# One kernel, a Performer attention layer and a mixture-of-experts layer: the order of the pipeline between them written out in 179 fine steps

## The chip, the cores and the metric

The kernel runs on one core of a Trainium2 chip. The metric is device microseconds of one execution. The engines are TensorE (PE), VectorE (DVE), ScalarE (ACT), GpSimd (POOL) and SyncE (SP, which issues most DMAs); each works through its own instructions strictly in order, and semaphores tie them together.

## What is computed

Two sandwiched layers on x of 4096 rows (2 x 2048) of 128 numbers, cut to what matters:

```python
def _phi(u, omega):
    proj = jnp.einsum('bhsk,mk->bhsm', u, omega)
    sq = 0.5 * jnp.sum(u * u, axis=-1, keepdims=True)
    stab = jnp.max(proj, axis=-1, keepdims=True)
    return jnp.exp(proj - sq - stab) / jnp.sqrt(m) + 1e-06
# attention: pq, pk = phi(q*scale), phi(k*scale); kv = pk^T v; z = sum(pk); out = (pq kv / pq z) @ wo
h = _performer_attn(x, wq, wk, wv, wo, omega)             # 16 heads of 8, 32 features each
x = _layernorm(x + h, ln1_g, ln1_b)
h2 = jax.nn.gelu(x @ w1 + b1, approximate=False) @ w2 + b2   # 128 -> 512 -> 128
x = _layernorm(x + h2, ln2_g, ln2_b)
# the expert layer: a shared expert and the 2 best of 8, 128 -> 512 -> 128 each
shared = silu(x_flat @ shared_w1.T) @ shared_w2.T
top_k_gates, top_k_idx = jax.lax.top_k(x_flat @ gate_w.T, 2)    # softmax of the two
selected = sum over the two of gate * (silu(x @ experts_w1[e]) @ experts_w2[e])
# around both: x = x + _layernorm(layer(_layernorm(x)))
```

## The kernel before

The 4096 rows are eight groups (NG) of four tiles of 128 rows, four groups (GB) a batch. The work has four stages.

**The attention loop** runs over the 32 tiles (`for j in range(2 * NT + 2)`, some 20 to 178 us). Per tile TensorE makes q, k, v and the features, VectorE the maxima and sums (`bias_parts`, L1189 to 1205), ScalarE the exponentials, TensorE the sum KV. In the second half the first batch's attention output is made alongside (`early`). VectorE also splits the experts' first weights into a high and a low fp16 half there (`split`, L1181 and 1183), at turns 4, 5, 9, 13, 15 and 21, 25, 29, 31; all but the first are loaded again from memory into W1S.

**The pipeline** (178 to 382 us) takes the eight groups through 29 stages, `STAGGER` 2 stages apart, each engine's program being the same double loop over steps and groups: for groups 4 to 7 the attention output (`num_den`, `turn_den`, `recip`, `spread_recip`, `turn_recip`, `divide`, `attn_out`, `res1`), then for each group norm1, its turn on TensorE, the up products (L804), gelu (L1021), the down products (L811), the residual add R2 (L1311), three normalizations with their statistics (L1113, L1117), roots on GpSimd (`rstd`, L445 and 449; `neg_mean`, L519 and 522) and scaling on ScalarE (L996); GpSimd multiplies and adds the second gain and bias (`affine`, L499 and 501) and makes the residual X (L538). The last norm goes to PL, is turned on TensorE, gives the gate logits (L823), the two best experts and each row's slot (the DVE part at stages 17 and 19); then GpSimd scatters the rows to their expert's list in memory, eight indirect DMAs a group (L505). The shared expert follows at stage 23: up (L611 to 613), silu (L1041), down (L857), and its result is copied and stored to memory (`sh`).

**The expert blocks** (387 to 520 us) take 38 blocks of 256 rows: load, turn, up, silu, down, gate, scatter back. The shared results are loaded behind the eighth block's load. **The tail** loads the routed results, adds, normalizes and stores.

## Time and profile before

| | us |
|---|---|
| median of 3 runs (lowest, highest) | 568.81 (568.45, 570.71) |
| the profiled execution, its own time | 568.62 |
| its span, first to last instruction | 566.9 |
| TensorE's mean granted clock, of full speed | 0.915 |

The profiled execution's own time is its span and what lies around it. TensorE is at 90% or more in most of the forty slices of the attention loop and of the expert blocks, and between 10% and 90% in the pipeline; its granted clock falls there too. A row of the profile names the line (L12 is line 12 of the kernel), the engine, the operation, the tile written and read, and the count.

### The profile page before, as it was taken

How to read it: one execution, taken by the hardware profiler on the slowest of the kernel's cores; microseconds unless marked ns; L12 is line 12 of the kernel's file. 1: busy time of each engine (PE TensorE's matmuls, PEld its weight loads, DVE VectorE, ACT ScalarE, POOL GpSimd, SP SyncE). 2: the span in 40 equal slices, each digit the busy share in tenths (PEclk: the TensorE clock that was granted, in tenths of full speed). 3: DMA queues.
4: the chain of work that ended last, by engine and by line, in shares of the span. 5: the costliest groups of instructions: out<-in, count | busy, mean ns of one | idle time of the engine just before them, and what ended most of it. 6: DMA issues, size and time to landing. Idle time of an engine off the chain costs nothing.

```text
span 566.9 us, 10616 instructions
## 1 busy us (share of the span) xinstructions
PE 450.2 (79%) x3392; PEld 351.9 (62%) x3392; DVE 298.1 (53%) x1258; ACT 263.7 (47%) x540; POOL 271.8 (48%) x408
## 2 busy tenths in 40 slices
PE   4699999999997999869841767996999999996000
PEld 2467776766764666548620545785999999996000
DVE  5788776857856357799636245401223322332372
ACT  3554555455445455655562244533544554452152
POOL 7300000101000146666888887770666666667592
PEclk9899999999999999997977778997999999999555
DMA  8930000000000000000000112445423222321721
GB/s 279 303 132 20 20 23 16 2 1 1 1 2 1 0 1 2 0 2 1 30 29 20 40 53 67 138 138 159 156 77 87 86 77 77 89 63 42 294 83 74
DMA packets 23221, 38.09 MB, mean 67 GB/s; under 512 B 4384, under 2 KB 14880, under 8 KB 22912
## 3 DMA queue, kind: packets, MB, share of 16 engines
q1 hardware_dynamic: 13248, 23.78, 13.5%
q0 software_dynamic: 4544, 9.45, 5.0%
q10 hardware_dynamic: 5376, 4.20, 2.2%
q8 instruction: 29, 0.48, 0.3%
q14 instruction: 24, 0.20, 0.1%
HBM read 21.74 MB, written 15.66 MB: 66 GB/s over the span
## 4 chain that ended last, share of the span: by engine, by line
PE 56%; POOL 23%; DVE 9%; issue 6%; DMA 3%; ACT 2%; SPq 0%; POOLq 0%; DVEq 0%; ACTq 0%
POOL xs L505 11%; PE pQKV L895 6%; PE pPQ L895 6%; PE pF L611 3%; PE pKV L688 3%; PE pF L613 3%; PE pF L612 3%; PE pQKV L811 3%; PE pPK L611 3%; PE pPK L612 2%; PE pPK L613 2%; POOL rs L449 2%; PE pPK L804 2%; PE pF L717 2%; DVE st L1113 2%
## 5 line engine op out<-in xcount | busy, mean ns | idle before, releaser
L578 POOL DMA_INDIRECT ys<-MID,PQT x78 | 75.7, 971 | 29.5 <-issue 29.2
L445 POOL TENSOR_TENSOR ve<-mv,eps 128x4 f32<-128x4 f32 x40 | 8.0, 201 | 165.1 <-DVE mv L1117 164.9
L505 POOL DMA_INDIRECT xs<-PL,SLOT x64 | 62.9, 983 | 19.1 <-issue 18.5
L449 POOL TENSOR_TENSOR rs<-ve,halves 128x4 f32<-128x4 f32 x40 | 40.7, 1018 | 3.1
L611 PE MATMUL pPK<-XFH,E1H 128*128 128x512 f16 x32 | 13.9, 433 | 32.5 <-ACT MID L1041 17.4
L895 PE MATMUL pQKV<-E,HT 128*128 x320 | 39.0, 275 | 0.0
L895 PEld LDWEIGHTS pQKV<-E,HT 128*128 128x128 f32 x320 | 37.3, 192 | 0.2
L895 PE MATMUL pPQ<-E,HT 128*128 x304 | 37.0, 275 | 0.0
L895 PEld LDWEIGHTS pPQ<-E,HT 128*128 128x128 f32 x304 | 35.4, 192 | 0.2
L1424 DVE TENSOR_SCALAR MID<-pQKV,PQT 128x128 f32<-128x128 f32 x40 | 12.2, 346 | 43.9 <-PE pQKV L895 43.9
L1189 DVE TENSOR_REDUCE MX<-pPK 128x16 f32<-128x512 f32 x32 | 21.8, 681 | 25.6 <-PE pPK L613 25.6
L811 PE MATMUL pQKV<-w_s,HT 128*128 128x128 f32 x256 | 32.8, 290 | 2.2 <-DVE MID L1311 1.8
L1424 DVE TENSOR_SCALAR MID<-pPQ,PQT 128x128 f32<-128x128 f32 x38 | 11.6, 346 | 43.0 <-PE pPQ L895 43.0
L804 PE MATMUL pPK<-ATX,w_s 128*128 128x512 f32 x64 | 31.5, 615 | 2.8 <-ACT ATX L1016 2.0
L811 PEld LDWEIGHTS pQKV<-w_s,HT 128*128 128x128 f32 x256 | 31.5, 204 | 2.5 <-DVE MID L1311 1.9
L1021 ACT ACTIVATE HT<-pPK,cols_s 128x512 f32<-128x512 f32 x32 | 21.9, 688 | 20.5 <-PE pPK L804 19.9
L1073 ACT ACTIVATE HT<-pF,wunscale 128x512 f32<-128x512 f32 x40 | 25.7, 687 | 8.2 <-PE pF L613 8.2
L935 ACT ACTIVATE PK<-pPK 128x512 f32<-128x512 f32 x32 | 19.2, 600 | 20.5 <-PE pPK L671 20.5
L611 PEld LDWEIGHTS pPK<-XFH,E1H 128*128 128x128 f16 x32 | 3.6, 113 | 39.5 <-ACT MID L1041 19.3
L942 ACT ACTIVATE PQT<-pF 128x512 f32<-128x512 f32 x32 | 19.2, 599 | 19.2 <-PE pF L711 19.2
L1073 ACT ACTIVATE HT<-pPK,wunscale 128x512 f32<-128x512 f32 x38 | 24.4, 687 | 5.0 <-PE pPK L613 4.9
L996 ACT ACTIVATE MID<-MID,nm,rs 128x128 f32<-128x128 f32 x64 | 25.7, 480 | 0.5 <-POOL nm L522 0.4
(258 smaller groups left out, 1275.8 us busy)
## 6 DMA issues: line engine op xcount, KB each, us to landing
PQT<-xs SPq DMA_DIRECT2D x39, 132.0 KB, 2.2
PQT<-in_ew1T SPq DMA_DIRECT2D x1, 2304.0 KB, 10.0
E<-in_ew2T SPq DMA_DIRECT2D x1, 2304.0 KB, 12.0
X<-in_x SPq DMA_DIRECT2D x8, 256.0 KB, 5.9
HT<-in_ew1T SPq DMA_DIRECT2D x8, 256.0 KB, 6.1
sh<-PK ACTq DMA_DIRECT2D x8, 256.0 KB, 2.6
PQT<-sh SPq DMA_DIRECT2D x8, 256.0 KB
PQT<-ys SPq DMA_DIRECT2D x4, 512.0 KB, 5.9
```

What stands on the lines that cost most here:

```text
L449: eng.tensor_tensor(rs[:, j, g, :], ve[:, j, g, :], halves[:], ALU.pow).then_inc(s_rs[j], 1)
L505: eng.indirect_dma_start(xs, bass.IndirectOffsetOnAxis(SLOT[:, g, t, a:a + 1], 0), PL[:, g, t, a, :], None).then_inc(s_scat[g], 16)
L578: eng.indirect_dma_start(ys, bass.IndirectOffsetOnAxis(XS[q][:, t, ID_AT:ID_AT + 1].bitcast(U32), 0), Y[q][:, t, :], None).then_inc(s_ysc[ ...
L611: nc.tensor.matmul(o, a[0], b_[0], start=True, stop=False)
L612: nc.tensor.matmul(o, a[0], b_[1], start=False, stop=False)
L613: return nc.tensor.matmul(o, a[1], b_[0], start=False, stop=stop)
L804: nc.tensor.matmul(pPK[c % 2][:], w1_s[:, c * P:(c + 1) * P], X1T, start=True, stop=True).then_inc(s_up, 1)
L811: m = nc.tensor.matmul(pQKV[:, t * P:(t + 1) * P], HT[:, c, t * P:(t + 1) * P], w2_s[:, c, :], start=(c == 0), stop=(c == FC - 1))
L895: m = nc.tensor.matmul(outs[k % 2][:, t * P:(t + 1) * P], h[:, c, t * P:(t + 1) * P], w[c], start=(c == 0), stop=(c == EC - 1))
L996: s = A(NY[n % 2][:, t * D:(t + 1) * D], src[:, t * D:(t + 1) * D], ACT.Identity, scale=rs[:, j, g, t:t + 1], bias=nm[:, j - 2, g, t:t + 1])
L1073: A(HT[:, k % 2 * 2 + h, :], banks[k % 2 * 2 + h][:], ACT.Silu, scale=wunscale[:]).then_inc(s_si, 1)
L1424: s = v.tensor_scalar(Y[q][:, t, :], (pQKV, pPQ)[k % 2][:, t * P:(t + 1) * P], XS[q][:, t, GATE_AT:GATE_AT + 1], None, ALU.mult)
```

## The change

- The pipeline is written in 179 steps, groups 17 steps apart; each piece of a group has a step k of its own on each engine. The attention of groups 4 to 7 (`attend`) has steps of its own, six behind. The shared expert comes in ten places (`SHARED`), each in two halves three steps apart: half of a down, half of an up.
- VectorE takes gain, bias (`affine_stats3`) and the residual X (`add_stats4`) from GpSimd. The residual into the second norm is added by TensorE in pQKV, by four identity products of X2T, which ScalarE writes from the turned N1 with the first gain and both biases; the products and sums for it on VectorE and R2 go.
- Routing products and logits go to pKV; shared up uses pF, shared down pPQ. The shared results stay in SUM on chip; `sh`, its stores and loads go.
- Expert weights 4 to 8 are split from EW1 at turns 5 to 9, 1 to 3 from W1S at turns 11, 13 and 15; five loads go. The turn of KV of the second batch moves ahead of the last features.
- Second buffers: NUM for groups 5 and 7, XFH and XFL of groups 4 to 7 in XN.

```diff
-        STAGGER, FIRST, STAGES = 2, 5, 29
-        SHARED = 23
-        def pipeline(stage):
-            for step in range(STAGGER * (NG - 1) + STAGES - FIRST):
+        STAGGER = 17
+        LATE, PACE, STEPS = 6, 3, 179
+        SHARED = [81, 105, 115, 132, 139, 144, 157, 163, 169, 175]
+        def pipeline(attend, stage, shared):
+            for s in range(STEPS):
                 for n in range(NG):
-                    if 0 <= step - STAGGER * n + FIRST < STAGES:
-                        stage(n, n % GB, step - STAGGER * n + FIRST)
+                    stage(n, s - STAGGER * n)
+                for n in range(GB, NG):
+                    attend(n, s - STAGGER * (n - GB) - LATE)
+                for m in range(NG + 2):
+                    for h in range(2):
+                        if s == SHARED[m] + h * PACE:
+                            shared(m, h)
+        num_buf = lambda n: NUMS[n % 2] if n >= GB else NUM[:]
+        recip_bank = lambda n: pPQ if n >= GB else pF[1]
+        wo_bank = lambda n: pPQ if n >= GB else pF[0]
...
-            for b in range(B):
-                for m in range(E // B):
-                    if b == 0:
-                        sp.wait_ge(s_batch, 1)
-                    else:
-                        sp.wait_ge(s_el, m + 2)
-                    w = ew1T[:, bass.ds(b * (E // B) + m + 1, 1), :].rearrange("p e h -> p (e h)")
-                    sp.dma_start(W1S[:, m, :], w).then_inc(s_stage[m], 16)
...
-                if k == UNROLL - 1:
-                    for h in range(2):
-                        sp.wait_ge(s_shst[h], 16 * (NG // 2))
-                    for n in range(NG):
-                        sp.dma_start(SUM[n], sh[n]).then_inc(s_shl, 16)
...
+            def attend(n, k):
+                if k == 11:
+                    rstd(1, n)
+            def stage(n, k):
+                if k == 15:
+                    rstd(2, n)
+                    neg_mean(2, n)
+                if k == 27:
+                    rstd(3, n)
+                    neg_mean(3, n)
+                if k == 30:
+                    rstd(4, n)
+                if k == 31 and n == NG - 1:
+                    pool.wait_ge(s_num, 2 * NG)
+                    zero_rows(FIL, 3, [[BW, E], [1, 2]], RESULTS, 2)
+                if 45 <= k < 45 + 3 * T and (k - 45) % 3 == 0:
+                    send(n, (k - 45) // 3)
+            pipeline(attend, stage, lambda m, h: None)
...
+            def down(n):
+                pe.wait_ge(s_x1t, 2 * n + 2)
+                wait(pe, s_no[2], n)
+                for t in range(T):
+                    nc.tensor.matmul(pQKV[:, t * P:(t + 1) * P], X2T[:, t * P:(t + 1) * P], ident[:],
+                                     start=(t == 0), stop=False, skip_group_check=True)
+                pe.wait_ge(s_ge, (n + 1) * FC)
+                for t in range(T):
+                    for c in range(FC):
+                        m = nc.tensor.matmul(pQKV[:, t * P:(t + 1) * P], HT[:, c, t * P:(t + 1) * P], w2_s[:, c, :],
+                                             start=False, stop=(t == T - 1 and c == FC - 1), skip_group_check=True)
+                m.then_inc(s_dn, 1)
...
+            def shared_up(m, h):
+                pe.wait_ge(s_xfl, m + 1)
+                for c in (2 * h, 2 * h + 1):
+                    pe.wait_ge(*((s_ss1, m * EC + c - 1) if m * EC + c >= 2 else (s_r1, NG)))
+                    three(pF[c % 2][:], [v[:, 0, c * P:(c + 1) * P] for v in (E1H, E1L)],
+                          [XFHS[m], XFLS[m]]).then_inc(s_su, 1)
+            def shared_down(m, h):
+                if h == 0:
+                    pe.wait_ge(*((s_sh, m) if m else (s_r1, NG)))
+                    pe.wait_ge(s_w2, 16)
+                    pe.wait_ge(s_ss1, (m + 1) * EC)
+                for t in (2 * h, 2 * h + 1):
+                    for c in range(EC):
+                        s = nc.tensor.matmul(pPQ[:, t * P:(t + 1) * P], HS[m % 2][c][:, t * P:(t + 1) * P],
+                                             E2[:, 0, c, :], start=(c == 0), stop=(c == EC - 1))
+                if h:
+                    s.then_inc(s_sd, 1)
+            def shared(m, h):
+                if 1 <= m <= NG:
+                    shared_down(m - 1, h)
+                if 0 <= m < NG:
+                    shared_up(m, h)
...
+                if j == 2 * NT + 1:
+                    turn_kv(1)
...
+            def attend(n, k):
+                if k == 0:
                     num_den(n)
-                if k == 1 and n >= GB:
+                if k == 1:
                     turn_den(n)
-                if k == 2 and n >= GB:
+                if k == 5:
                     turn_recip(n)
-                if k == 3 and n >= GB:
-                    pe.wait_ge(s_r1, n)
-                    attn_out(n, pPQ)
-                if k == 5:
-                    pe.wait_ge(s_no[1], n + 1)
-                    wait(pe, s_x1t, n)
-                    turn(pT, lambda t: N1[:, t * P:(t + 1) * P]).then_inc(s_nT, 1)
                 if k == 7:
-                    pe.wait_ge(s_x1t, n + 1)
+                    attn_out(n)
+            def stage(n, k):
+                if k == 0:
+                    turn_n1(n)
+                if k == 2:
                     for c in range(FC):
-                        if n * FC + c >= 2:
-                            pe.wait_ge(s_ge, n * FC + c - 1)
-                        nc.tensor.matmul(pPK[c % 2][:], w1_s[:, c * P:(c + 1) * P], X1T,
-                                         start=True, stop=True).then_inc(s_up, 1)
+                        up(n, c)
                 if k == 8:
...
+                    down(n)
+                if k == 31:
+                    turn_xf(n)
+                if k == 36:
+                    logits(n)
+                if k == 41:
+                    count_rows(n)
+            pipeline(attend, stage, shared)
...
+            def x1_turned(n):
+                wait(act, s_up, n * FC)
+                act.wait_ge(s_nT, n + 1)
+                A(X1T, pT[:], ACT.Identity, scale=cols_s[:, 0:1], bias=cols_s[:, 1:2]).then_inc(s_x1t, 1)
+                wait(act, s_dn, n)
+                A(X2T, pT[:], ACT.Identity, scale=cols_s[:, 0:1], bias=b12[:]).then_inc(s_x1t, 1)
...
+            def attend(n, k):
+                if k == 0:
                     copy_nums(n)
+                if k == 8:
                     spread_recip(n)
...
+            def stage(n, k):
+                if k == 0:
+                    x1_turned(n)
+                if k == 2:
                     for c in range(FC):
...
+                        gelu(n, c)
                 if k == 17:
...
+                    norm2(n)
+                if k == 23:
+                    norm3(n)
+                if k == 32:
+                    copy_row(n)
+                if k == 33:
+                    xf_turned(n)
+                if k == 40:
+                    tanh_gap(n)
+            def shared(m, h):
+                if 2 <= m <= NG + 1 and h == 0:
+                    shared_out(m - 2)
+                if 0 <= m < NG:
+                    silu(m, h)
+            pipeline(attend, stage, shared)
...
+            def affine_stats3(n):
+                dve.wait_ge(s_no[2], n + 1)
+                y = NY[n % 2].rearrange("p (t d) -> p t d", t=T)
+                v.tensor_tensor(y, y, rows_s[:, 0, :].unsqueeze(1).to_broadcast([P, T, D]), ALU.mult).then_inc(s_n2g, 1)
+                dve.wait_ge(s_n2g, n + 1)
+                v.tensor_tensor(y, y, rows_s[:, 1, :].unsqueeze(1).to_broadcast([P, T, D]), ALU.add).then_inc(s_y2, 1)
+                hold(s_y2, n + 1, at=3)
+                stats(3, n, NY[n % 2])
+            def add_stats4(n):
+                dve.wait_ge(s_no[3], n + 1)
+                v.tensor_tensor(row(X, n), row(X, n), NY[n % 2], ALU.add).then_inc(s_x1, 1)
+                hold(s_x1, n + 1, at=4)
+                stats(4, n, row(X, n))
...
+                    if T < j <= 2 * T + 1:
+                        split(j - 1, EW1[:, (j - 1) * HID:j * HID])
...
+                    if j in (11, 13, 15):
+                        m = (j - 11) // 2
+                        dve.wait_ge(s_stage[m], 16)
+                        hold(s_stage[m], 16, at=0)
+                        split(m + 1, W1S[:, m, :])
...
+            def attend(n, k):
+                if k == 4:
+                    recip(n)
...
                     divide(n)
...
+                if k == 7:
                     res1(n, pPQ)
...
+            def stage(n, k):
+                if k == 1:
+                    norm1(n)
                 if k == 13:
...
+                    stats2(n)
                 if k == 19:
...
+                    affine_stats3(n)
+                if k == 25:
+                    add_stats4(n)
+                if k == 28:
+                    norm4(n)
+                if k == 34:
+                    xf_lo(n)
+                if k == 38:
+                    choose(n)
+                if k == 41:
+                    place(n)
+            pipeline(attend, stage, lambda m, h: None)
```

The functions that the steps call hold what the stages before held (the removed stage bodies are left out above; their operations are the same but for what the list names).

## Rows read from the trace of the kernel before

**Rows 1.** The page: span; busy us of each engine (share) xinstructions.

```profile
span 566.9 us, 10616 instructions
...
PE 450.2 (79%) x3392; PEld 351.9 (62%) x3392; DVE 298.1 (53%) x1258; ACT 263.7 (47%) x540; POOL 271.8 (48%) x408
```

**Rows 2.** The page: chain that ended last, shares by line.

```profile
POOL xs L505 11%; PE pQKV L895 6%; PE pPQ L895 6%; PE pF L611 3%; PE pKV L688 3%; PE pF L613 3%; PE pF L612 3%; PE pQKV L811 3%; PE pPK L611 3%; PE pPK L612 2%; PE pPK L613 2%; POOL rs L449 2%; PE pPK L804 2%; PE pF L717 2%; DVE st L1113 2%
```

**Rows 3.** Stretches: length, busy us by engine, TensorE's clock, DMA share, GB/s.

```profile
218.00:232.00 14.00, 12.88 (x89) 8.80 (x88) 9.74 (x51) 8.98 (x18) 8.70 (x15) 1.00 0.01 2
310.00:331.00 21.00, 10.08 (x64) 7.54 (x64) 8.29 (x64) 9.10 (x21) 17.03 (x23) 0.74 0.09 31
```

**Rows 4.** GpSimd, 264 to 382 us: busy, mean ns | idle before; L505's min/median/max.

```profile
L505 POOL DMA_INDIRECT xs<-PL,SLOT x64 | 62.9, 983 | 19.1 <-issue 18.5 <-DVE SLOT L1365 0.6
L449 POOL TENSOR_TENSOR rs<-ve,halves 128x4 f32<-128x4 f32 x12 | 12.4, 1031 | 0.9
L538 POOL TENSOR_TENSOR X<-X,MID 128x512 f32<-128x512 f32 x4 | 5.1, 1282 | 0.1
L505 POOL DMA_INDIRECT xs<-PL,SLOT x64: 954/958/1835, 269.8 to 381.2; - x64
```

**Rows 5.** By shape, 200 to 340 us: busy us, mean ns | idle before.

```profile
L996 ACT ACTIVATE MID<-MID,nm,rs 128x128 f32<-128x128 f32 x60 | 24.1, 480 | 0.5 <-POOL nm L522 0.4
...
L1113 DVE BATCH_NORM_STATS2 st<-MID 128x6 f32<-128x128 f32 x60 | 13.0, 279 | 6.2 <-issue 5.9
...
L1117 DVE BATCH_NORM_AGGREGATE mv<-st 128x2 f32<-128x6 f32 x108 | 10.1, 156 | 1.2
...
L1124 DVE TENSOR_SCALAR PL<-X,mv,rs 128x128 f32<-128x128 f32 x28 | 7.7, 338 | 9.3 <-POOL rs L449 9.3
```

**Rows 6.** Timeline, one group: start us, us, engine line op.

```profile
203.78 3.95 PE L804 MATMUL pPK<-ATX,w_s 128*128 128x512 f32 x8
...
205.00 1.49 ACT L1021 ACTIVATE HT<-pPK,cols_s 128x512 f32<-128x512 f32 x2 [4.95 <-PE pPK L804]
...
209.08 1.06 PE L724 MATMUL pF<-headpick,DEN 128*128 128x16 f32 x8
...
210.00 3.82 PE L811 MATMUL pQKV<-w_s,HT 128*128 128x128 f32 x32
...
213.65 1.06 PE L731 MATMUL pF<-ident,RDX 128*128 128x128 f32 x8
...
214.80 0.69 DVE L1237 TENSOR_TENSOR ATX<-pF,NUM 128x512 f32<-128x512 f32 x1 [0.79 <-issue]
```

**Rows 7.** Timeline and stretch at TensorE's lower clock, 253 to 262 us.

```profile
253.60 1.11 PE L618 MATMUL pT<-ident,MID 128*128 128x128 f32 x4 [3.70 <-DVE MID L1124]
...
260.00:262.00 2.00, 2.00 (x12) 2.00 (x11) 1.88 (x20) 0.20 (x1) 1.84 (x4) 0.50 0.00 0
```

**Rows 8.** Silu's line: count, ns min/median/max, first and last start.

```profile
L1041 ACT ACTIVATE HT<-pPK,wunscale x16: 671/687/688, 292.3 to 368.9; 128x512 f32<-128x512 f32 x16
...
L1041 ACT ACT_TABLE_LOAD  x1: 1283/1283/1283, 291.0 to 291.0; - x1
```

**Rows 9.** Timeline, attention loop on VectorE: two plain turns, one split.

```profile
46.04 0.68 DVE L1189 TENSOR_REDUCE MX<-pPK 128x16 f32<-128x512 f32 x1
...
49.49 0.69 DVE L1189 TENSOR_REDUCE MX<-pPK 128x16 f32<-128x512 f32 x1 [0.56 <-PE pPK L613]
...
168.45 0.48 DVE L1181 TENSOR_SCALAR E1H<-HT,wscale 128x512 f16<-128x512 f32 x1
...
168.97 0.75 DVE L1183 SCALAR_TENSOR_TENSOR E1L<-HT,wscale,E1H 128x512 f16<-128x512 f32 x1
```

**Rows 10.** Timeline: the first group's turn of N1.

```profile
178.28 0.63 PE L618 MATMUL pT<-ident,MID 128*128 128x128 f32 x4 [1.70 <-DVE MID L1124]
```

**Rows 11.** Timeline: the last scatter and the first product of the expert blocks.

```profile
381.22 0.96 POOL L505 DMA_INDIRECT xs<-PL,SLOT  x1 [0.30 <-issue]
...
387.29 0.66 PE L877 MATMUL pT<-ident,PQT 128*128 128x128 f32 x2 [3.79 <-DMA PQT<-xs]
```

469 lines of the change are left out of this document (202 added, 267 removed).

## The prediction

> **What bounds the kernel now.** I read the page's head first [rows 1]: a span of 566.9 us in which no engine is busy throughout, TensorE 79%. A share like that is an average over stages, so the chain that ended last comes next, by line [rows 2]: its largest share is GpSimd's row scatter (L505, 11%, 62 us, which is all 64 of them), ahead of TensorE's lines with 6% and less. The table of stretches [rows 3] then shows two halves. While the first groups pass, 218 to 232 us, one group takes about 14 us and TensorE is busy 12.9 of 14 us. Later, 310 to 331 us, GpSimd is busy 17.0 of 21 us (the rest is the 0.3 us of issue per scatter), TensorE 10.1 of 21, at a mean clock of 0.74. So the pipeline is TensorE-bound for some 85 us and GpSimd-bound for the 118 us from 264 us to the last scatter, which ends at 381.22 + 0.96 = 382.2 us [rows 11]. Before it lies the attention loop (to about 178 us), behind it the expert blocks and the tail, which the change hardly touches. Whatever the change is worth is: when does the last scatter end?
>
> **GpSimd.** A group now costs it eight scatters of 0.98 + 0.3 us = 10.2, three root steps of 0.2 + 1.03 us (with gaps 3.9), the negated means 1.0 and three additions or products over a whole tile of 1.28 us each = 3.8 [rows 4]. The change moves those three to VectorE: GpSimd falls from about 19 to 15 us a group, 8 x 3.8 = 31 us less in all, and is never the bound again unless groups follow faster than 15 us. It is the right thing to remove; the question is what is late next. VectorE takes the three over at about 0.69 us each (L1237 [rows 6] is nearly the same shape) and drops three such operations of its own (two of the gain and bias on XN, one residual add). So VectorE's sum stays near 14 us a group, 3.3 more for one with attention.
>
> **TensorE.** It gains four identity products per group (X2T into pQKV), a quarter of the 16 products of the down projection at 3.65 us net, so 0.9 us each, 7 us in all. ScalarE gains one 0.76 us copy a group.
>
> **The order is now the bound.** Engines work in the order of the 179 steps, and groups are 17 steps apart. I walked one period, from one group's turn of N1 on TensorE (step 17n) to the next, with start-to-start times of the rows. For a period that also carries attention of group n+4 the chain is:
> - turn of N1 and its scaled copy to the first up product 1.5; four up products 3.95, the last gelu ends 0.7 behind them [rows 6]
> - ScalarE then runs the tanh and the third norm of group n-1, four times 0.48 with overlaps = 1.8 [rows 5], and only then the copy of DEN, 0.8: both stand ahead of it in step 6
> - TensorE's turn of DEN 0.9, then the down projection with the identity products 0.9 + 3.65, and only behind it (step 11) the turn of the reciprocal, 1.15 to the division [rows 6]
> - VectorE, one behind the other: division 0.7, statistics of the down result 1.3 (four times 0.28, four times 0.16, with overlaps and waits), first residual 0.7 (taken as the division's) with statistics 1.3, XFL of group n-1 0.7 (again), norm1 of group n+1, four times 0.34 with overlaps, 1.05 [rows 5, 6], which releases TensorE.
>
> Sum 21.2 us, of which TensorE works about 15.7 and stands idle 3.6 in one piece at the end. The kernel before passes such a group in about 14 us [rows 3], but pays later. The first period lacks group n-1 and loads a table: 19.9. So four attention periods take 19.9 + 3 x 21.2 = 83.5 us.
>
> The periods without attention: in the fifth, norm3 of the previous group ends 8.1 us in, its addition and statistics 10.2, GpSimd's root 11.6 (behind the first scatter pair), norm4 12.7, statistics 14.0, XFL and norm1 16.4. In the sixth the same with a table load and norm2 a little late, 17.4. In the seventh the shared expert comes in twice (SHARED 105 and 115): four pieces of 1.85 down and 1.3 up are 12.6 us more TensorE work, and the placement of group 4 and all that follows it waits behind the first two: 24.7. From the last group's turn to its last scatter: its own chain is interleaved with eight more shared pieces before the turn of XF (36 us in), routing ends 44.4 us in, four scatter pairs 10.6: 55.1.
>
> Sum: 83.5 + 16.4 + 17.4 + 24.7 + 55.1 = 197.1 us from the first turn to the last scatter's end. Now it is 382.2 - 178.3 = 203.9 [rows 10, 11]. **Gain 6.8 us** at full clock.
>
> **What the attention loop pays.** Expert weights 4 to 8 are split at loop turns 5 to 9, so that 6, 7, 8 and 11 get a split that they didn't have, and turns 21, 25, 29 and 31 lose theirs. One split is 0.48 + 0.75 = 1.23 us of VectorE [rows 9]. A plain turn takes 3.45 us with 2.7 us of VectorE work in it and at most about 0.56 us of waiting [rows 9], so three splits in a row don't fit: 3.7 less 1.1 of slack in turns 7 and 8, less about 1 in the long turn 9, plus about 0.5 in turn 11, gives **+2 us** (between 0, if TensorE's queued work covers it, and 4.9, all four exposed). What the late turns gain I take as 0: TensorE is their bound. The turn of KV is now ahead of the last features and waits there some 2 us for VectorE's masking; but before, the first turn of N1 stood waiting 1.7 us behind it [rows 10], so +0.2.
>
> **The clock.** Before, a hole of 3.70 us ahead of 253.6 us left TensorE at its lower level (1.2 GHz) until 262 us [rows 7]; a hole of 1.70 us ahead of 178.3 us did not, its four turns took 0.63 us in place of 1.11 [rows 10]. The new holes, 3.6 us in each of four periods, are nearest to the first. A drop costs 2 us (if the clock returns within 4 to 5 us of work) to 4.5. I take it in about two thirds of the four periods and once more in the sixth: **+6 us**, between 0 and 20. The Trainium skill's page TensorE: Matmul & The Clock Gate (Part 1) says that the throttled state is the default and activity releases it; by that rule, the trace agrees with it, holes of this kind speak against this change.
>
> **Tables.** Silu starts at step 81 and gelu still runs at 87, 104 and 121. A load is 1.28 us, and silu's line has one now [rows 8]; gelu and silu alternate, so there are five from silu's first instead of one: 5.1 us of ScalarE, of which my walk has 1.7 on the path and the rest in waits for TensorE. If silu's table holds gelu too, it is 1.7 less. The Trainium skill's page ScalarE: Activation LUTs (Table sets) gives the rule to batch calls by set, and 2.66 us for a switch with its drain; the rows show 1.28 us from 291.0 us and the next activation right behind it, at 292.3. By the page's price the path would have about 1.7 more.
>
> **The shared results** stay on chip. 2 MB of stores and 2 MB of loads go; the loads stood behind the eighth block load on SP's queue, and TensorE was busy through, so this gives nothing but perhaps 1 us at the first blocks: **-1**. The time from the last scatter to the first block product, 387.29 - 382.2 = 5.1 us [rows 11], stays: placement and the filler memset are done 10 us ahead of the last scatter.
>
> **Total** against the profiled execution, 568.6 us (its span 566.9 and 1.7 around it; the median of the runs, 568.8, is as good as the same): 568.6 - 6.8 + 2 + 0.2 + 6 - 1 = 569.0. Small waits that a walk leaves out add some: I give **569.5 us**.
>
> **Rivals.**
> - The holes are there but the clock holds. For it: the holes are a little shorter than the one that ended at the low level. Against it: they are much nearer to that one than to the one that did not. Time 569.5 - 6 = 563.5, faster.
> - Slower: GpSimd's root for norm3 sits behind the last scatter pair of the group two back. In my walk it ends at 6.35 us of the period and is wanted at 6.5. A first scatter can take 1.83 instead of 0.98 us (the largest of its 64 [rows 4]), and any slip of TensorE's routing shifts all four pairs. From the point where it ends later than the last gelu, each microsecond goes through norm3, the copy of DEN, the turn of DEN and the down projection into every period. With 2 us in six periods: 569.5 + 12 = 581.5.
> - The change does what it says: pieces lie so that no engine waits for an order, and 17 steps cost what TensorE needs, about 17 us a group. Then 7 x 17 + 55 = 174 instead of 197 and no holes: 569.5 - 23 - 6 = 540.5; half of that, 555, is as near as I'd go. Against it: the four operations of VectorE in a row above are in the listed order, and so is the turn of the reciprocal behind down.
> - The split costs nothing and tables are shared: 569.5 - 2 - 1.7 = 566. This stays with the forecast.
>
> **How the numbers follow.** Forecast 0.38 (563 to 576 is its own range), clock holds 0.20, GpSimd's slip 0.24, full flow or half of it 0.18. About 0.5%, 2.8 us, is what a measurement of this kernel can tell from no change: 566.0 to 571.7. Of the forecast's 0.38, some 0.06 lie below, 0.22 within, 0.10 above; a little of the clock case is within. Faster 0.39, same 0.26, slower 0.35. The range goes to half of the full-flow case and to the slip case: 554 to 583.
>
> **What the profile after would show.** Right: the up products of successive groups (now about 14 us apart) start about 20, 21, 21, 21 us apart, then 16 to 18, then about 25; TensorE's longest idle of a period ends at VectorE's norm of N1; the clock row dips in the first 85 us of the pipeline; GpSimd is out of the chain but for the last scatters; five table loads from silu's first on. Wrong: up products closer than 18 us in the attention periods; TensorE waiting for ScalarE's copy of DEN for more than 2 us (the slip); first turn of N1 later than 184 us or earlier than 178; the last scatter more than 10 us away from 383.

## The result and the profile after

The changed kernel takes 581.64 us at the median (579.17 to 585.40) against 568.99 us (568.44 to 571.01) for the kernel before on the same chip: a ratio of 1.0218, 95% interval 1.0190 to 1.0247. The ratio is that of the means, which lie 12.4 us apart (the medians 12.65). Its profiled execution took 581.07 us, 12.1 us of span more than before. The page after (its span, the engines, and the chain that ended last by line, which answer to [rows 1, 2]):

```profile
span 579.0 us, 10704 instructions
...
PE 470.0 (81%) x3456; PEld 365.3 (63%) x3456; DVE 296.5 (51%) x1245; ACT 272.6 (47%) x552; POOL 246.1 (42%) x384
...
PE pPK L763 7%; PE pQKV L927 6%; PE pPQ L927 6%; PE pF L611 4%; PE pPQ L822 4%; PE pF L613 3%; PE pF L612 3%; PE pQKV L775 3%; PE pKV L688 3%; PE pPK L611 3%; PE pPK L612 3%; PE pPK L613 3%; POOL xs L507 2%; PE pF L724 2%; PE pT L618 2%
```

GpSimd is relieved as intended: 25.7 us less work (31 forecast), and the row scatter falls from the first place of the chain (11%) to 2%. In its place stands L763, the up products of the pipeline: 32 products, each of them two records. They are the same products as before, and yet they cost 12.9 us more (section 5 of the two pages, before, then after; busy us, mean ns):

```profile
L804 PE MATMUL pPK<-ATX,w_s 128*128 128x512 f32 x64 | 31.5, 615 | 2.8 <-ACT ATX L1016 2.0
...
L763 PE MATMUL pPK<-ATX,w_s 128*128 128x512 f32 x64 | 44.4, 846 | 5.5 <-ACT ATX L997 2.7
```

The timeline on TensorE shows why. These are turns of N1 (pT from MID), which open each group's period, and the up products behind them; the brackets hold the idle time before and who ended it:

```profile
178.06 0.60 PE L618 MATMUL pT<-ident,MID 128*128 128x128 f32 x4
...
197.79 1.12 PE L618 MATMUL pT<-ident,MID 128*128 128x128 f32 x4 [3.11 <-DVE MID L1180]
199.83 5.65 PE L763 MATMUL pPK<-ATX,w_s 128*128 128x512 f32 x8 [0.93 <-ACT ATX L997]
...
244.06 0.98 PE L618 MATMUL pT<-ident,MID 128*128 128x128 f32 x4 [3.34 <-DVE MID L1180]
246.40 5.99 PE L763 MATMUL pPK<-ATX,w_s 128*128 128x512 f32 x8
...
267.67 0.71 PE L618 MATMUL pT<-ident,MID 128*128 128x128 f32 x4 [3.34 <-DVE MID L1180]
269.75 6.26 PE L763 MATMUL pPK<-ATX,w_s 128*128 128x512 f32 x8
...
287.58 0.66 PE L618 MATMUL pT<-ident,MID 128*128 128x128 f32 x4 [1.69 <-DVE MID L1180]
...
308.08 1.11 PE L618 MATMUL pT<-ident,MID 128*128 128x128 f32 x4 [2.98 <-DVE MID L1180]
...
334.90 0.66 PE L618 MATMUL pT<-ident,MID 128*128 128x128 f32 x4 [0.51 <-DVE MID L1180]
```

Five of the seven periods end with one hole of 3.0 to 3.3 us that VectorE's norm1 ends, and behind it the four up products take 5.65 to 6.3 us instead of 3.95 [rows 6]. The fifth period ends with a hole of 1.69 us, and its up products take 6.6 us too (3.78 and 2.82, in two pieces); behind the last, of 0.51 us, they run at full speed. Two stretches in the view by windows (columns as in [rows 3]) give the granted clock around two of the holes, where 1.00 is the upper of the two levels and 0.50 the lower:

```profile
244.00:253.00 9.00, 8.94 (x28) 4.80 (x32) 4.67 (x35) 4.08 (x6) 6.06 (x9) 0.62 0.09 30
...
289.00:295.00 6.00, 5.37 (x8) 2.18 (x8) 4.37 (x34) 3.57 (x5) 4.29 (x7) 0.50 0.12 38
```

In both, TensorE is busy nearly throughout and yet runs at the lower level for most of the time. The end of the pipeline, against [rows 11]:

```profile
393.33 0.96 POOL L507 DMA_INDIRECT xs<-PL,SLOT  x1 [0.31 <-issue]
```

From the first turn to the end of the last scatter now takes 394.29 - 178.06 = 216.2 us, against 203.9 before. The first turn of N1 starts 0.2 us earlier, and from the last scatter to the end of the span it is 184.7 us in both kernels. So the whole loss of 12.1 us of span lies in the pipeline. The periods, turn to turn, against the walk of the prediction:

| period | 1 | 2 | 3 | 4 | 5 | 6 | 7 | last turn to last scatter | sum |
|---|---|---|---|---|---|---|---|---|---|
| walked | 19.9 | 21.2 | 21.2 | 21.2 | 16.4 | 17.4 | 24.7 | 55.1 | 197.1 |
| after | 19.7 | 22.8 | 23.5 | 23.6 | 19.9 | 20.5 | 26.8 | 59.4 | 216.2 |
| after_again | 19.7 | 22.6 | 25.1 | 24.1 | 18.8 | 18.7 | 27.2 | 59.4 | 215.6 |
| fill_holes (below) | 19.7 | 20.7 | 22.5 | 23.1 | 17.2 | 18.5 | 25.1 | 60.0 | 206.8 |

The walk is at full clock; the prediction added 6 us for the clock in all. after_again is the changed kernel once more, in a later set of runs: the same program differs by up to 1.8 us in a single period from one execution to the next and by 0.6 us in the sum, so only the sum, or several periods that agree, can carry a small difference.

### The profile page after: what moved, and what is told of

It is laid out like the page before. It is cut to its first block, busy times and chain, and to the rows that moved or that the text cites. A ratio compares the mean times of both kernels' runs of the same rounds, so it can differ in the third digit from the quotient of the medians.

```text
span 579.0 us, 10704 instructions
## 1 busy us (share of the span) xinstructions
PE 470.0 (81%) x3456; PEld 365.3 (63%) x3456; DVE 296.5 (51%) x1245; ACT 272.6 (47%) x552; POOL 246.1 (42%) x384
## 4 chain that ended last, share of the span: by engine, by line
PE 69%; ACT 8%; DVE 8%; POOL 7%; issue 4%; DMA 2%; SPq 0%; POOLq 0%; DVEq 0%; ACTq 0%
PE pPK L763 7%; PE pQKV L927 6%; PE pPQ L927 6%; PE pF L611 4%; PE pPQ L822 4%; PE pF L613 3%; PE pF L612 3%; PE pQKV L775 3%; PE pKV L688 3%; PE pPK L611 3%; PE pPK L612 3%; PE pPK L613 3%; POOL xs L507 2%; PE pF L724 2%; PE pT L618 2%
## 5 line engine op out<-in xcount | busy, mean ns | idle before, releaser
L507 POOL DMA_INDIRECT xs<-PL,SLOT x64 | 64.1, 1001 | 18.0 <-issue 18.0
L763 PE MATMUL pPK<-ATX,w_s 128*128 128x512 f32 x64 | 44.4, 846 | 5.5 <-ACT ATX L997 2.7
L440 POOL TENSOR_TENSOR held<-halves 128x1 f32<-128x1 f32 x47 | 10.1, 215 | 70.8 <-DVE SLOT L1384 42.0
L1248 DVE TENSOR_REDUCE MX<-pPK 128x16 f32<-128x512 f32 x32 | 21.8, 680 | 26.5 <-PE pPK L613 26.4
L763 PEld LDWEIGHTS pPK<-ATX,w_s 128*128 128x128 f32 x64 | 15.9, 269 | 28.5 <-issue 23.8
L775 PE MATMUL pQKV<-w_s,HT 128*128 128x128 f32 x256 | 29.9, 275 | 0.0
L1129 ACT ACTIVATE HT<-pF,wunscale 128x512 f32<-128x512 f32 x40 | 25.7, 687 | 7.5 <-PE pF L613 7.5
L775 PEld LDWEIGHTS pQKV<-w_s,HT 128*128 128x128 f32 x256 | 29.2, 192 | 0.0
L975 ACT ACTIVATE PQT<-pF 128x512 f32<-128x512 f32 x32 | 19.2, 599 | 21.2 <-PE pF L710 21.2
L1251 DVE TENSOR_REDUCE MX<-pPQ 128x16 f32<-128x512 f32 x32 | 22.0, 687 | 4.5 <-PE pPQ L613 2.5
```

Of the source, the lines that this page charges most:

```text
L507: eng.indirect_dma_start(xs, bass.IndirectOffsetOnAxis(SLOT[:, g, t, a:a + 1], 0), PL[:, g, t, a, :], None).then_inc(s_scat[g], 16)
L763: nc.tensor.matmul(pPK[c % 2][:], w1_s[:, c * P:(c + 1) * P], X1T, start=True, stop=True).then_inc(s_up, 1)
L775: m = nc.tensor.matmul(pQKV[:, t * P:(t + 1) * P], HT[:, c, t * P:(t + 1) * P], w2_s[:, c, :], start=False, stop=(t == T - 1 and c == FC - ...
L1129: A(HT[:, k % 2 * 2 + h, :], banks[k % 2 * 2 + h][:], ACT.Silu, scale=wunscale[:]).then_inc(s_si, 1)
```

## The experiments

Ratios are to the kernel before, run on the same chip. Its median was 567.51 us beside fill_holes, norm1_early, silu_for_gelu and before_moved, 570.47 beside den_first, roots_first, early_filled and all_orders, 569.58 beside after_again, shared_later and back_on_gpsimd, and 570.00 beside orders_only. after, all_orders, orders_only and shared_later ran ten times, the others four. The "stretch" is from the first turn of N1 to the end of the last scatter in the profiled execution.

| kernel | median us | ratio (95%) | stretch us | mean clock |
|---|---|---|---|---|
| before | 568.99 | 1 | 203.9 | 0.915 |
| after | 581.64 | 1.0218 (1.0190 to 1.0247) | 216.2 | 0.914 |
| after_again | 580.53 | 1.0209 (1.0160 to 1.0257) | 215.6 | 0.925 |
| silu_for_gelu | 579.72 | 1.0225 (1.0164 to 1.0286) | 213.3 | 0.914 |
| fill_holes | 574.11 | 1.0106 (1.0039 to 1.0172) | 206.8 | 0.939 |
| norm1_early | 576.42 | 1.0169 (1.0100 to 1.0237) | 210.4 | 0.922 |
| den_first | 579.59 | 1.0176 (1.0151 to 1.0202) | 213.4 | 0.919 |
| roots_first | 584.26 | 1.0240 (1.0202 to 1.0277) | 219.6 | 0.912 |
| early_filled | 575.22 | 1.0092 (1.0069 to 1.0116) | 206.4 | 0.937 |
| orders_only | 568.54 | 0.9972 (0.9953 to 0.9990) | 203.8 | 0.923 |
| all_orders | 567.14 | 0.9954 (0.9928 to 0.9981) | 200.2 | 0.936 |
| shared_later | 573.49 | 1.0055 (1.0029 to 1.0080) | 203.8 | 0.934 |
| back_on_gpsimd | 588.99 | 1.0336 (1.0277 to 1.0396) | 226.6 | 0.906 |
| before_moved | 561.57 | 0.9873 (0.9819 to 0.9927) | 198.5 | 0.913 |

**The theory** behind the first set: the written order leaves one hole per period on TensorE, ended by norm1, and the clock that each hole costs is dearer than forecast. Rivals: GpSimd's roots behind the scatters, and the table loads.

### fill_holes: the order kept, TensorE kept busy

```diff
             def turn_n1(n):
-                pe.wait_ge(s_no[1], n + 1)
                 if n:
                     pe.wait_ge(s_x1t, 2 * n)
+                    fill(pT, (0, 3, 3, 3, 3, 2, 2, 0)[n])   # products whose result nothing reads
...
+                pe.wait_ge(s_no[1], n + 1)
...
             def turn_xf(n):
+                fill(pKV, 2 if n in (4, 5) else 0)
```

> The changed kernel with idle holes of TensorE filled: products of w1 with itself go into the bank that is about to be overwritten, three of 0.97 us ahead of the turn of N1 of groups 1 to 4, two for groups 5 and 6, two ahead of the turn of XF of groups 4 and 5. Nothing is moved and no wait is taken away. My theory (holes of the order, and the clock falls in them, seven times): the clock stays at 2.4 GHz, up products take 3.95 instead of 5.6 to 6.3 us, each of six periods is 2 to 2.5 us shorter, 581.6 - 13 = 568.5 us. Rival (the clock costs little, since the slow products hide behind ScalarE's and VectorE's work): 580 to 583 us.

Measured 574.11 us, ratio 1.0106: 1.1 points, some 6 us, below the changed kernel, by adding work. Timeline and windows on TensorE, as above:

```profile
242.61 0.66 PE L618 MATMUL pT<-ident,MID 128*128 128x128 f32 x4 [0.77 <-DVE MID L1186]
244.19 4.01 PE L768 MATMUL pPK<-ATX,w_s 128*128 128x512 f32 x8
```

```profile
242.00:251.00 9.00, 7.53 (x44) 3.37 (x44) 6.01 (x43) 6.17 (x13) 6.31 (x9) 1.00 0.09 30
```

The up products are back at 4.0 us and the clock at 1.00, so the cost of the clock behind the holes is shown: 9.4 us of the stretch in the profiled executions (216.2 to 206.8), some 6 us by the ratios. The two agree: outside the stretch the profiled execution of fill_holes is 3.3 us longer (366.1 against 362.8 us), 1.6 of them ahead of the first turn and 1.6 between the last scatter and the first product of the expert blocks, where TensorE waits for the load. It fell short of the expected 13 us; one reason is that what comes next is late: in this period the scatter pair that ends at 247.6 stands ahead of the root for norm3, and norm3 is then in the chain (chain of waits, start us, us, what):

```profile
246.59 0.96 POOL xs L507
247.86 1.05 POOL rs L451
...
249.90 1.25 ACT MID L1018 x3
251.14 0.58 ACT DEN L990
...
251.77 1.06 PE pF L731 x8
```

That is the start of the slip that the prediction names, and it shows only once the lower clock no longer hides it: in the changed kernel's fourth period the chain holds no piece of GpSimd at all. Behind the turn of DEN the order is as walked.

### silu_for_gelu: no table changes

```diff
-                A(HT[:, c, :], pPK[c % 2][:], ACT.Gelu, bias=cols_s[:, 2 + c:3 + c]).then_inc(s_ge, 1)
+                A(HT[:, c, :], pPK[c % 2][:], ACT.Silu, bias=cols_s[:, 2 + c:3 + c]).then_inc(s_ge, 1)
```

> The changed kernel with silu in gelu's place in the feed-forward layer, so that one activation table serves the pipeline and the loads between gelu and silu go (it computes another function there, and its row choices differ). My theory: six of ScalarE's table loads of 1.28 us go, of which about 2 us in all were on the path: 579 to 580 us. Rival (the alternation of the tables is what made the kernel slower): 8 us or more, 573 us or less.

Ratio 1.0225, that of the changed kernel, and 579.72 us, within the 579 to 580 that were expected. In the changed kernel there are three loads at silu's line and, from silu's first on, two more at gelu's:

```profile
L1044 ACT ACT_TABLE_LOAD  x3: 1283/1283/1283, 278.4 to 349.8; - x3
```

The interval, 1.0164 to 1.0286, excludes the rival's 8 us, so the tables are out as the cause of the 12 us. But it is too wide to tell whether the loads cost nothing or the forecast's 1.7 us: the chain of the changed kernel holds three of the five (at 291.57, 338.45 and 349.80 us), and the stretch without them is 2.3 to 2.9 us shorter, the tail 1.2 us (58.2 against 59.4 in both executions of the changed kernel).

### norm1_early, den_first, roots_first: one order each

```diff
 norm1_early, VectorE and ScalarE:
-                if k == 1:
+                if k == (-5 if n else 1):
                     norm1(n)
...
-                if k == 0:
+                if k == (-1 if n else 0):
                     x1_turned(n)
 den_first, ScalarE, attend:
-                if k == 0:
+                if k == -1:
                     copy_nums(n)
 roots_first, GpSimd:
-                if k == 27:
+                if k == 19:
                     rstd(3, n)
                     neg_mean(3, n)
-                if k == 30:
+                if k == 27:
                     rstd(4, n)
```

> The changed kernel with two pieces of each group but the first put earlier: VectorE's norm1 goes from step 1 to step -5, ahead of the previous group's down statistics and of the residual of the attention, and ScalarE's copies of the turned N1 from step 0 to step -1, ahead of norm2. My theory (TensorE waits at the end of each period for a queue order, not for data): the hole of 3.1 to 3.3 us ahead of the turn of N1 goes in groups 1 to 4, the up products start 2 to 3 us earlier in a period, and with the hole goes the drop of the clock, another 2 us: 4 us in each of five to six periods, 581.6 - 22 = 560 us (555 to 568). Rival (the period is set by the chain through norm3, the copy of DEN and the down products, whatever comes before): not more than 3 us in all, 578 to 582.

> The changed kernel with one piece moved: ScalarE's copies of DEN and NUM (attention of group n+4) go from step 0 to step -1 of the attention, so that they stand ahead of the tanh and of the third norm of the groups before. My theory (ScalarE's order delays TensorE's turn of DEN by some 1.0 to 1.4 us in groups 1 to 3, and norm3 is 1.3 us later in exchange, which nobody waits for there): 3 to 5 us less than the changed kernel, about 577 us. Rival (the wait only moves, since the place and the residual on VectorE wait for the tanh and norm3, and the reciprocal stands behind them): no change, 580 to 582 us.

> The changed kernel with GpSimd's order changed: the root for norm3 goes from step 27 to 19, ahead of the last scatter of the group two back, the root for norm4 from 30 to 27, ahead of the first scatter. My theory (GpSimd is hardly on the path: norm3 was held by 0.5 us in a period, norm4 by 1 us in the periods without attention): 2 to 4 us less, 578 us. Rival (GpSimd's queue is what shifts every period, 2 us each): 12 us less, 570 us.

None did what was hoped: 1.0169, 1.0176 and 1.0240 against 1.0218, and none is clear of the changed kernel's interval (22, 3 to 5 and 2 to 4 us less had been expected). The second and third leave the last link as it was, so the same hole stands ahead of the turn of N1 (den_first, then roots_first):

```profile
268.42 1.11 PE L618 MATMUL pT<-ident,MID 128*128 128x128 f32 x4 [2.98 <-DVE MID L1180]
```

```profile
267.44 0.90 PE L618 MATMUL pT<-ident,MID 128*128 128x128 f32 x4 [3.27 <-DVE MID L1180]
```

norm1_early closes that hole and opens two others inside the period, and the clock falls as before (TensorE's timeline):

```profile
236.06 0.60 PE L618 MATMUL pT<-ident,MID 128*128 128x128 f32 x4
238.57 1.12 PE L788 MATMUL pKV<-gwT_s,SQ 128*128 128x8 f32 x8 [1.90 <-DVE XFL L1339]
239.54 5.53 PE L763 MATMUL pPK<-ATX,w_s 128*128 128x512 f32 x8
...
249.21 1.56 PE L731 MATMUL pF<-headpick,DEN 128*128 128x16 f32 x8 [1.99 <-ACT DEN L984]
...
252.45 5.63 PE L775 MATMUL pQKV<-w_s,HT 128*128 128x128 f32 x32
```

The copy of DEN is late because it stands behind norm3 on ScalarE, and norm3 waits for the negated mean, which stands behind the root on GpSimd (ScalarE's timeline):

```profile
246.94 1.65 ACT L1012 ACTIVATE MID<-MID,nm,rs 128x128 f32<-128x128 f32 x4 [1.05 <-POOL nm L524]
248.49 0.67 ACT L984 ACTIVATE DEN<-pF,DSN 128x512 f32<-128x512 f32 x1
```

This period takes 25.2 us, more than in the changed kernel (23.6 and 24.1 in its two executions). That the roots alone give nothing speaks against GpSimd's slip as the cause of the 12 us.

### early_filled, all_orders, orders_only: together, with and without filling

early_filled is norm1_early with dead products ahead of the turn of DEN (one) and of the logits (two); all_orders adds den_first and roots_first to it; orders_only is all_orders without the dead products.

```diff
             def turn_den(n):
+                if n >= GB:
+                    pe.wait_ge(s_r1, n)
+                    fill(pPQ, 1)
...
             def logits(n):
+                if n + 2 < NG:
+                    pe.wait_ge(s_ge, (n + 2) * FC)
+                    fill(pPK[0], 2)
```

> norm1_early with TensorE's remaining holes filled: two products of 0.97 us ahead of the logits, one ahead of the turn of DEN. My theory (order and clock are two causes that add): the clock stays at 2.4 GHz through the attention periods, 6 us less than norm1_early, 570 us (567 to 573). Rival (the clock is no cost once the order is better, the products then only take TensorE's time): 576 to 580 us.

> The four together: norm1 and the turned copies early, the copy of DEN first, the roots ahead of the scatters, TensorE's holes filled. My theory (the slowdown is made of queue orders and of the clock that follows from them): 565 us (560 to 570), the kernel before or better. Rival (one chain through all engines sets the period and each change only shows the next wait): 572 us or more.

> all_orders without its dead products on TensorE: norm1 and the copy of X1T early, the copy of NUM and DEN early, the roots for norm3 and norm4 early, and nothing that fills the holes. Theory (orders and filling are worth their own sums): the filling was worth 4.4 us in early_filled against norm1_early, so this is 4 to 5 us over all_orders, a ratio of 1.001 to 1.006 to the kernel before, with up products of 5.6 to 6.2 us behind some of the holes. Rival (with all orders in place TensorE's holes are too short to cost its clock, so the filling is dead work): the same as all_orders or less, a ratio of 0.990 to 0.996. Other rival (orders only widen the holes when nothing fills them, which is why den_first and roots_first gave nothing): a ratio of 1.010 to 1.020, like norm1_early.

| | holes not filled | filled |
|---|---|---|
| norm1 early only | 1.0169 | 1.0092 |
| all three orders | 0.9972 | 0.9954 |

With norm1 early, the two other orders are worth 2.0 points, 11 us; alone, they were worth 0.4 points and less than nothing. Filling is worth 0.8 points with norm1 early alone, where the up products of groups 2, 3, 5 and 6 took 5.4 to 5.8 us, and 0.2 points, which is within the noise, with all three orders. early_filled, at 575.2 us, lay between its theory (567 to 573) and its rival (576 to 580); all_orders, at 567.1, was as expected (560 to 570). A period of orders_only on TensorE shows where the late link went:

```profile
235.24 1.06 PE L618 MATMUL pT<-ident,MID 128*128 128x128 f32 x4
237.50 1.85 PE L788 MATMUL pKV<-gwT_s,SQ 128*128 128x8 f32 x8 [1.20 <-DVE XFL L1339]
239.20 6.02 PE L763 MATMUL pPK<-ATX,w_s 128*128 128x512 f32 x8
...
247.22 1.04 PE L731 MATMUL pF<-headpick,DEN 128*128 128x16 f32 x8
```

The turn of DEN waits for nothing, and 22.0 us pass to the next turn instead of 25.2. The clock still falls: the up products of groups 3 to 6 take 5.4 to 6.0 us here, and 3.9 to 4.0 in all_orders. That is 7 us of TensorE's busy time, and yet it is worth 3.6 us in the stretch of the profiled executions and 1 us by the ratios. The theory for orders_only, that the filling is worth its 4.4 us here too, missed: it is worth about 1 us, and its ratio lies just above the range of the first rival. With the orders right, nearly the whole gain is in the orders; with the orders as written, filling alone gave 1.1 points.

### back_on_gpsimd, before_moved: the moved operations by themselves

```diff
 back_on_gpsimd, against the changed kernel, GpSimd:
+                if k == 18:
+                    affine(n, s_no[2], NY[n % 2], NY[n % 2], rows_s[:, 0, :], rows_s[:, 1, :], s_n2g, s_y2)
                 if k == 27:
                     rstd(3, n)
                     neg_mean(3, n)
+                    pool.wait_ge(s_no[3], n + 1)
+                    eng.tensor_tensor(row(X, n), row(X, n), NY[n % 2], ALU.add).then_inc(s_x1, 1)
 before_moved, against the kernel before, VectorE (and the same taken from GpSimd):
                 if k == 11:
+                    dve.wait_ge(s_no[2], n + 1)
+                    y = NY[n % 2].rearrange("p (t d) -> p t d", t=T)
+                    v.tensor_tensor(y, y, rows_s[:, 3, :].unsqueeze(1).to_broadcast([P, T, D]), ALU.mult).then_inc(s_n2g, 1)
+                    dve.wait_ge(s_n2g, n + 1)
+                    v.tensor_tensor(y, y, rows_s[:, 4, :].unsqueeze(1).to_broadcast([P, T, D]), ALU.add).then_inc(s_y2, 1)
...
+                    v.tensor_tensor(row(X, n), row(X, n), NY[n % 2], ALU.add).then_inc(s_x1, 1)
```

> The changed kernel with one part undone: the products with the gain and the bias and the residual X of every group go back from VectorE to GpSimd, in their old places of the chain; everything else stays. Theory (the change gave GpSimd room that the pipeline needs; before_moved took 7 us off by this alone): GpSimd's queue in each period is fuller by the 1.9 us that it was relieved of, roots and scatters come later, and the time is 3 to 8 us over that of the changed kernel, a ratio of about 1.03. Rival (in the pipeline TensorE and its clock set the periods, so that what GpSimd was relieved of is worth nothing there, and VectorE's relief even helps): the same as the changed kernel or less, a ratio of 1.015 to 1.022.

> The kernel before, in its old order of 29 stages, with only the three whole-tile operations of a group (second gain, second bias, residual X) moved from GpSimd to VectorE. My theory (GpSimd's sum sets the old pipeline from 264 us on, and removing work from it is worth what it says if the order stays): GpSimd's 21 us per group fall to 17, but its work starts some 3 us later for VectorE's load: 569.0 - 13 = 556 us (550 to 562). Rival (taking work from GpSimd gives nothing since VectorE, busy 17 of 18 us at 246 to 264 us, becomes the bound): 566 to 573 us.

> The changed kernel as it is, on the same chip as the two others, so that they can be compared with it directly. Both theories: a ratio of 1.02 to the kernel before, with the turns of N1 about 23.5 us apart from the second to the fifth.

Moving the three operations to VectorE in the old order gives 0.9873, 7 us faster than before, and this is the fastest kernel of all that ran: it beats both. The 7 us are about half of the 13 us that had been expected. Undoing the move in the changed kernel costs 1.3 points (1.0336 against 1.0209 in one set), 7 us, as expected. So the move is worth the same in both orders within the intervals (about 0.5 points for the one and 0.8 for the other), and what is left of the change, 1.0336, costs some 19 us by itself. GpSimd's busy time in one period, back_on_gpsimd:

```profile
270.00:291.00 21.00, 17.91 (x84) 11.47 (x84) 9.14 (x67) 10.84 (x18) 16.82 (x24) 0.76 0.08 26
```

16.8 of 21 us, where the fifth period of the changed kernel had 13.5 of 20. The walk had put GpSimd's sum far below the period, and yet its relief counts. Against after_again the stretch is 11.0 us longer: nothing in the first four periods together (0.7 us less), 2.6 us in each of the fifth and the sixth, where scatters and roots stand in the chain and each operation ahead of them is paid, and 6.5 us behind the last turn of N1 (65.9 against 59.4), more than in both together. In before_moved GpSimd's scatter is still first in the chain of the pipeline (chain of 180 to 377 us, by line):

```profile
by line: POOL xs L505 31.2%; issue 14.8%; PE pQKV L805 7.5%; PE pPK L798 6.7%; POOL rs L449 5.8%; DVE st L1107 4.9%; DVE mv L1111 2.6%; PE pF L711 1.9%; PE pF L718 1.9%; DVE MID L1118 1.5%; DVE MID L1313 1.4%; PE pPQ L733 1.4%; DVE ATX L123
```

### shared_later

```diff
-        SHARED = [81, 105, 115, 132, 139, 144, 157, 163, 169, 175]
+        SHARED = [81, 109, 116, 132, 139, 153, 160, 166, 172, 178]
```

> The kernel of all_orders, with the pieces of the shared expert given out at steps 81, 109, 116, 132, 139, 153, 160, 166, 172 and 178, so that more of them lie behind the count of the fifth group and behind the last group's turns, where TensorE still waits. Theory (holes that clock and queues make): the seventh period, 26.2 us between the copies of X1T in all_orders, and the stretch from the last of them to the last scatter, 62.5 us, shorten by 2 to 6 us together, for a ratio of about 0.985 to 0.99 to the kernel before. Rival (the end is bound by TensorE's sum and by the tail's own chain, wherever the shared pieces lie): the time of all_orders again, a ratio of 0.993 to 0.998.

A miss for both: 1.0055 against 0.9954 for all_orders, 6 us slower by the medians. In the profiled executions 3.6 us of it lie in the stretch, and 2.8 between the last scatter and the first product of the expert blocks (8.8 us against 6.0 in all_orders): TensorE is still at the last pieces of the shared expert then, until 392.8 us, and the first product then waits for the copy of their result. The seventh period and the tail took 28.6 and 65.6 us instead of 26.4 and 64.2. So the places of the shared expert matter, and these later ones are worse; which of the ten does it was not tried.

## Why the prediction was right and wrong

The range, 554 to 583, held 581.64 us. The likeliest case, 569.5 us and "the same within 0.5%", did not: the kernel is slower by 2.2%. That the range held, by 1.4 us, is luck: its upper end came from the case of GpSimd's slip, which is not what happened. Of the signs of being wrong one came true, the last scatter at 394.3 us, 11.3 us from 383 where 10 were allowed; TensorE's waits for the copy of DEN stayed under 2 us. Point by point:

**What bounds it before, and GpSimd's relief: right.** GpSimd left the chain (11% to 2%), and the move by itself is worth 7 us (before_moved). The question "what is late next" had the right answer, norm1 behind VectorE's row of operations.

**The walk of the attention periods: right.** The four periods with attention were walked at 83.5 us; with the holes filled they took 86.0. Between the turn of DEN and the next turn of N1 each link agrees. In the changed kernel's fourth period (chain of waits; start us, us, what):

```profile
255.37 1.06 PE pF L731 x8
...
261.99 0.70 DVE ATX L1296
...
265.94 0.57 DVE XFL L1339
266.52 1.10 DVE MID L1180 x4
```

Turn of DEN to division 6.6 us (walked 0.9 + 4.55 + 1.15 = 6.6); division to the turn of N1 5.7 us (walked 5.75).

**The clock: the term that was mis-sized.** The step said: a drop in about two thirds of the four periods and once more in the sixth, +6 us, out of 0 to 20. In fact the up products of all of groups 1 to 6 (counted from 0) ran at the lower level for the most part, at a cost of 1.7 to 2.7 us each. By the up products that is 1.7 + 1.8 + 2.0 + 2.3 + 2.7 + 2.4 = 12.9 us, of which fill_holes gave back 9.4 in the stretch. So it is the number of drops that was wrong, six for three or four, and not the price of one (12.9 / 6 = 2.15 us of TensorE's time, 9.4 / 6 = 1.6 us in the stretch, 2 us in the forecast). The forecast was also short of its own working: two thirds of four drops and one more are 3.7, which at 2 us are 7.3 us and not 6. The reason that I took two thirds was that the new holes, 3.6 us, lay near the one of 3.70 us [rows 7] and far from the one of 1.70 us that had cost nothing [rows 10]. The second part of that does not hold: see the last section. The sentence from the Trainium skill that spoke against this change (TensorE: Matmul & The Clock Gate, Part 1: throttled by default, released by activity) weighed more than I gave it; the trace agrees with it.

**The periods without attention and the tail: walked too short.** In fill_holes periods 5 to 7 took 60.8 us against 58.5 walked, and the tail 60.0 against 55.1. After, the tail's 59.4 us are 37.6 to the last turn of XF (walked 36), and 48.8 to the end of routing (walked 44.4). Two waits are plain there: the last logits wait 2.65 us for XFL, and the last group's tanh stands behind two silus, whose products ran at the lower clock (0.50 from 378 to 380 us; the timeline on TensorE, then the chain):

```profile
375.74 1.03 PE L788 MATMUL pKV<-gwT_s,SQ 128*128 128x8 f32 x8 [2.65 <-DVE XN L1339]
```

```profile
381.05 0.69 ACT MID L1044
...
382.32 0.10 ACT TH L1037
```

In the fifth period the chain after the up products is tanh, placement, two scatters, a root, two scatters, a root, the negated mean, norm2's scaling, and only then the copy of X1T (chain of waits):

```profile
276.74 0.10 ACT TH L1037
...
278.89 1.12 POOL xs L507
...
288.57 0.80 ACT ATX L997
```

The walk had there norm3 and one root behind the first scatter pair, 16.4 us in all.

**The splits: +2 us, measured 1.5, and hidden in the sum.** The first turn of N1 came at 178.06 us, 0.2 us earlier than before, which looks like no cost. But VectorE's first maximum of a turn of the loop tells otherwise: the same two turns, ahead of the added splits and behind them, first in the kernel before, then after:

```profile
42.59 0.69 DVE L1189 TENSOR_REDUCE MX<-pPK 128x16 f32<-128x512 f32 x1
...
66.26 0.69 DVE L1189 TENSOR_REDUCE MX<-pPK 128x16 f32<-128x512 f32 x1 [0.56 <-PE pPK L613]
```

```profile
41.10 0.69 DVE L1248 TENSOR_REDUCE MX<-pPK 128x16 f32<-128x512 f32 x1
...
66.24 0.68 DVE L1248 TENSOR_REDUCE MX<-pPK 128x16 f32<-128x512 f32 x1
```

These are turns 6 and 12. The loop was 1.5 us ahead and lost all of it (23.67 us between the two before, 25.14 after; after_again lost 1.4). Turn by turn it went much as the prediction had it: 0.8, 0.6 and 1.0 us lost in turns 6 to 8, 1.4 won back in the long turn 9, 0.5 lost in turn 11. What hid it is the start of the loop, which varies by 1.4 us among the executions of the changed kernel and its variants. Behind these turns only 0.2 us were gained.

**The tables: five loads, right in number; their cost, 1.7 us on the path, neither shown nor refuted:** silu_for_gelu's ratio is too coarse for it, its stretch is 2.3 to 2.9 us shorter. **The shared results: -1, measured 0.** From the last scatter to the end it is 184.7 us in both profiled executions (182.1 in after_again).

**The rivals.** "The clock holds" is refuted by the windows, "full flow" by the periods. GpSimd's slip gave the nearest time, 581.5 us, but by a mechanism that did not carry it: roots_first takes the root ahead and nothing is gained, and in the fourth period the chain has no GpSimd in it. Scatters do stand in it in the fifth and sixth, but behind a placement that the tanh released. A time that fits doesn't make a mechanism right.

Summed anew: the stretch came out 216.2 - 197.1 = 19.1 us over the walk. Of these 9.4 are what fill_holes took back (the clock), and 9.7 what its own stretch still has over the walk, 4.9 of them in the tail. So 568.6 - 6.8 + 19.1 - 0.2 = 580.7 us, against 581.07 for the profiled execution.

**What stays open.** Which of its places makes shared_later lose; how much of the loss of the tail is the shared expert's place and how much ScalarE's order; and what else the new order still costs when its holes are gone, since all_orders, which has the moved operations too, lies 0.8 points, 5 us, behind before_moved.

## What to carry to other kernels

An order written out by hand for all engines is only as good as its one late link, and taking that link away alone only moves the hole: norm1, the copy of DEN and the roots were worth little one by one and 14 us together. Walk the period link by link, as here, but go on after the first late link until no engine waits for an order. Price every hole of some 3 us on TensorE at its own length plus the products behind it at half the clock (here 1.7 to 2.7 us each), not at a share of the cases, and take that as the most it costs: with the orders right, the same slow products cost 1 us in all. And when a change has a part that relieves the bound and a part that reorders everything, run the first part alone: here it was the only one worth having.

## What was not expected of the hardware

**A hole of 1.7 us has no fixed price.** In the kernel before, a wait of 1.70 us ahead of the first turn left the up products at 3.98 us (the turns at 0.63 [rows 10]). In before_moved the same wait, in the same place, is followed by slow ones:

```profile
178.43 0.63 PE L612 MATMUL pT<-ident,MID 128*128 128x128 f32 x4 [1.70 <-DVE MID L1118]
179.93 5.40 PE L798 MATMUL pPK<-ATX,w_s 128*128 128x512 f32 x8 [0.87 <-ACT ATX L1010]
```

Two executions of the changed kernel show it too. The hole of 1.69 us ahead of 287.58 us left two up products at 3.78 us; in after_again the same program has the same hole, and they take 1.99:

```profile
288.44 0.66 PE L618 MATMUL pT<-ident,MID 128*128 128x128 f32 x4 [1.69 <-DVE MID L1180]
...
290.27 1.99 PE L763 MATMUL pPK<-ATX,w_s 128*128 128x512 f32 x4 [0.38 <-ACT ATX L997]
```

So one row that shows no drop is no proof that holes of that length are free; and the drop may show only some us behind the hole, after a turn that still ran at full speed.

**Dead work on TensorE shortened the kernel.** fill_holes added 20 products over 512 columns (40 in the records), 18.5 us of TensorE's busy time, and took about 6 us off.

**A table load takes its 1.28 us and no more.** Five of them in the pipeline more or less (silu_for_gelu) moved the time by less than the interval of the measurement. The load at 291.57 us is followed by the gelu at 292.86, with nothing between, and the one at 278.39 starts 0.02 us behind norm3. The Trainium skill (ScalarE: Activation LUTs, What ACT_TABLE_LOAD costs) has 2.66 us for a switch with a drain; the trace shows 1.28.
